# RWKV block at the end of a fused kernel: feed-forward rows mixed on GpSimd, and a rewritten last section

**Profiler page.** How to read it: one execution, slowest core, us unless ns; L and a number is a source line. 1 busy time by engine, 2 the same in 40 slices (tenths; PEclk the granted TensorE clock), 3 DMA queues, 4 the chain that set the end, 5 groups by cost and what they waited for, 6 DMA issues and landing times.

```text
span 973.0 us, 21447 instructions
## 1 busy us (share of the span) xinstructions
PE 935.8 (96%) x8296; PEld 788.4 (81%) x8296; DVE 590.3 (61%) x974; ACT 462.5 (48%) x1026; POOL 416.6 (43%) x572
## 2 busy tenths in 40 slices
PE   6999999989999999999999999999999999999998
PEld 4777777976789888898897888898888888678776
DVE  5899986778444443334464443334436756999883
ACT  3777875268443333333344334333332344566565
POOL 2164345867366233333166333333323862343231
PEclk9999999999999999999999999999999999999999
DMA  9100000310011111011101111011100200000000
GB/s 291 48 23 2 2 2 12 127 55 2 16 57 39 49 54 53 23 38 52 52 7 55 50 54 54 22 38 54 49 23 17 54 2 1 2 1 7 13 6 22
DMA packets 24146, 37.13 MB, mean 38 GB/s; under 512 B 4432, under 2 KB 16528, under 8 KB 23824
## 3 DMA queue, kind: packets, MB, share of 16 engines
q1 hardware_dynamic: 24080, 36.23, 12.2%
HBM read 35.17 MB, written 1.05 MB: 37 GB/s over the span
## 4 chain that ended last, share of the span: by engine, by line
PE 72%; DVE 11%; POOL 6%; issue 5%; ACT 4%; DMA 1%; SPq 0%; DVEq 0%; POOLq 0%; ACTq 0%
PE ps L1295 18%; PE ps L790 13%; PE ps L1312 9%; PE ps L1354 6%; PE ps L1962 5%; PE ps L1330 4%; PE ps L892 3%; PE ps L1340 2%; DVE sb L2490 2%; DVE sb L656 1%; POOL sb L837 1%; PE ps L421 1%; PE ps L2040 1%; POOL sb L839 1%; DVE sb L650 1%
## 5 line engine op out<-in xcount | busy, mean ns | idle before, releaser
L837 POOL TENSOR_TENSOR sb<-sb 128x256 fp32r<-128x256 f32 (+1 forms) x128 | 103.0, 804 | 279.1 <-DMA sb<-in_heads_a 142.5
L1295 PE MATMUL ps<-sb 128*128 128x512 f32 x768 | 187.8, 396 | 1.0 <-issue 1.0
L1295 PEld LDWEIGHTS ps<-sb 128*128 128x128 f32 x768 | 139.5, 188 | 33.0 <-ACT sb L1428 3.2
L790 PE MATMUL ps<-sb 128*128 128x256 f32 x1152 | 148.9, 286 | 0.2 <-DVE sb L938 0.2
L790 PEld LDWEIGHTS ps<-sb 128*128 128x128 f32 x1152 | 141.4, 191 | 2.4 <-issue 0.6
L839 POOL TENSOR_TENSOR sb<-sb 128x256 fp32r<-128x256 f32 (+1 forms) x128 | 115.4, 901 | 10.0
L1525 DVE SCALAR_TENSOR_TENSOR sb<-ps,sb 128x512 fp32r<-128x512 f32 x64 | 45.1, 747 | 96.3 <-ACT sb L1461 96.3
L1312 PE MATMUL ps<-sb 128*128 128x256 f32 x768 | 99.2, 285 | 0.4 <-DVE sb L1493 0.4
L1505 DVE TENSOR_REDUCE sb<-ps 128x8 f32<-128x520 f32 x32 | 22.4, 700 | 126.6 <-PE ps L1330 126.6
L1312 PEld LDWEIGHTS ps<-sb 128*128 128x128 f32 x768 | 95.0, 191 | 3.0 <-issue 0.9
L1428 ACT ACTIVATE sb<-ps,sb 128x512 f32<-128x512 f32 x64 | 43.8, 685 | 107.9 <-PE ps L1295 107.8
(11 more groups left out here) (221 smaller groups left out, 1655.2 us busy)
## 6 DMA issues: line engine op xcount, KB each, us to landing
sb<-in_heads_a SPq DMA_DIRECT2D x32, 386.0 KB, 3.1
sb<-in_heads_c SPq DMA_DIRECT2D x16, 256.0 KB, 3.6
sb<-in_heads_b SPq DMA_DIRECT2D x32, 128.0 KB, 3.0
sb<-in_mlp_a SPq DMA_DIRECT2D x16, 128.5 KB, 2.1
sb<-in_mlp_b SPq DMA_DIRECT2D x16, 128.0 KB, 2.1
sb<-in_w_r SPq DMA_DIRECT2D x1, 2048.0 KB, 7.6
sb<-in_encT SPq DMA_DIRECT2D x1, 1024.0 KB, 7.2
sb<-in_ctx SPq DMA_DIRECT2D x1, 1024.0 KB, 7.9
```

The costliest lines, as they stand in the source:

```text
L790: last = pe.matmul(m.acc(t), lhsT[x], rhs[w], start=opens and n == 0, stop=False, skip_group_check=True)
L837: pool.tensor_tensor(high, src, one, ALU.mult).then_inc(*G.did(name + "_high", u))
L1295: last = pe.matmul(m.ps[u][:, c, :], m.w_parts[u][w][:, (KD * q + k) * P:(KD * q + k + 1) * P], rows[x][:, k, c * 512:(c + 1) * 512], star ...
```

**Timings so far.**

| what | value |
| --- | --- |
| time, median of 3 runs | 977.78 us (975.96 to 978.29) |
| the profiled execution: time, span | 974.81 us, 973.0 us |
| TensorE busy, of the span | 935.8 us (96%) |
| VectorE (DVE) busy | 590.3 us (61%) |
| ScalarE (ACT) busy | 462.5 us (48%) |
| GpSimd (POOL) busy | 416.6 us (43%) |
| granted TensorE clock | 0.998 |
| gating of tile 7 by GpSimd (L2678) | starts 957.60 us, 0.74 us |
| last add of attention to x, tile 7 (L2543) | starts 959.56 us, 0.42 us |
| last operation (L2557) | starts 970.46 us, 0.42 us |

**Computes.**

```
x1  = x + (group_norm(scan output) * silu(xg @ Wg.T)) @ Wo.T
xc  = layer_norm(x1)
sx2 = concat([state[:, 0:1] - xc[:, :1], xc[:, :-1] - xc[:, 1:]], axis=1)   # row before minus row
xk2 = xc + sx2 * ffn_maa_k          # one factor a column
xr2 = xc + sx2 * ffn_maa_r
rr  = sigmoid(xr2 @ Wfr.T)          # receptance
kk  = square(relu(xk2 @ Wfk.T))     # keys
out = x1 + rr * (kk @ Wfv.T)
```

**Modification.** For tiles 0 to 4 GpSimd computes sx2, multiplies it by both factors and adds the rows (`ffn_mix`), into a new double buffer `xkr`; keys and receptance are then two terms each, with the unmixed weights. For tiles 5 to 7 (`TWO_TERMS`) the keys stay as they were, and for the receptance the rows and the rows before are copied side by side into `xkr`, by ScalarE (tile 5) or VectorE (tiles 6 and 7), so that one product covers 128 rows. For tile 7 the gating is done by VectorE in two halves and the last layer norm by VectorE's `bn_stats`, with one power on GpSimd. The orders of TensorE, ScalarE, VectorE and GpSimd in the last section change. The scaled weights go to buffers of their own.

```diff
@@ -1925,6 +1925,7 @@
 LAST = TILES - 1
 APART = (LAST - 2, LAST)
 LONE = range(LAST - 3, TILES)
+TWO_TERMS = range(LAST - 2, TILES)
 TILE_SIGNALS = ("a_state", "xa", "lora", "xx", "mixes", "mixed", "xm", "td1", "td", "td2", "rkvg", "rkv", "tanh",
                 "gate", "ew", "w", "ruk", "s0", "vrep0", "av0", "vrep1", "av1", "scan0", "scan1", "rs0",
                 "rs1", "o", "cv", "og", "centered", "square", "gsum", "gstd", "normed", "nT", "y",
@@ -1946,12 +1947,12 @@
     for sem, value in before:
         pool.wait_ge(sem, value)
     wide = lambda name, n: bc(m.cols(name), 2, [P, KD, n])
+    pool.tensor_tensor(m.headsum_u, bc(m.headsum[:, :], 1, [P, KD, P]), wide("u", P), ALU.mult)
     pool.tensor_tensor(m.wfks, m.wr[:, W_FK, :, :], wide("ffn_k", D), ALU.mult)
-    pool.tensor_tensor(m.wfrs, m.wr[:, W_FR, :, :], wide("ffn_r", D), ALU.mult)
-    pool.tensor_tensor(m.headsum_u, bc(m.headsum[:, :], 1, [P, KD, P]), wide("u", P), ALU.mult).then_inc(m.s_scaled, 1)
+    pool.tensor_tensor(m.wfrs, m.wr[:, W_FR, :, :], wide("ffn_r", D), ALU.mult).then_inc(m.s_scaled, 1)
     pool.wait_ge(m.s_scaled, 1)
-    pool.tensor_tensor(m.wr[:, W_FK, :, :], m.wr[:, W_FK, :, :], m.wfks, ALU.subtract)
-    pool.tensor_tensor(m.wr[:, W_FR, :, :], m.wr[:, W_FR, :, :], m.wfrs, ALU.subtract).then_inc(m.s_scaled, 1)
+    pool.tensor_tensor(m.wfk1, m.wr[:, W_FK, :, :], m.wfks, ALU.subtract)
+    pool.tensor_tensor(m.wfr1, m.wr[:, W_FR, :, :], m.wfrs, ALU.subtract).then_inc(m.s_scaled, 1)
 
 
 def rwkv_tensor(pe, m, ph, rows_split, before):
@@ -2089,7 +2090,7 @@
 
     @of_tile
     def attended(i):
-        pe.wait_ge(*done["gated"].at(i))
+        pe.wait_ge(*done["gated"].at(i + 1 if i == LAST else i))
         product(m.c0[:, 0:D], [(m.yT[:, k, :], m.wr[:, W_O, k, :]) for k in range(KD)]).then_inc(*done["wo"].did(i))
 
     @of_tile
@@ -2103,16 +2104,26 @@
             last = pe.transpose(m.key_bank(i)[:, k * P:(k + 1) * P], m.xn_last[i % 2][:, k * P:(k + 1) * P], m.ident[:, :])
         last.then_inc(*done["f_turned"].did(i))
 
-    ffn_parts = [(m.wr[:, W_FK, :, :], m.wr[:, W_FR, :, :], k, 1) for k in range(KD)]\
-        + [(m.wfks, m.wfrs, k, 0) for k in range(KD)]
+    ffn_parts = [(m.wfk1, m.wfr1, k, 1) for k in range(KD)] + [(m.wfks, m.wfrs, k, 0) for k in range(KD)]
+
+    def key_half(i, e):
+        return product(m.key_bank(i)[:, e * P:(e + 1) * P],
+                       [(wk[:, k, e * P:(e + 1) * P], m.xc[:, k, :, s:s + S]) for wk, _, k, s in ffn_parts])
 
     @of_tile
     def ffn_keys(i):
-        pe.wait_ge(*done["xc"].at(i))
-        pe.wait_ge(*done["f_state"].at(i))
+        if i in TWO_TERMS:
+            pe.wait_ge(*done["xc"].at(i))
+            pe.wait_ge(*done["f_state"].at(i))
+            key_half(i, 0)
+            if i == LAST - 1:
+                attended(LAST)
+            key_half(i, 1).then_inc(*done["kk_raw"].did(i))
+            return
+        pe.wait_ge(*done["xkr"].at(i))
         for e in range(KD):
             last = product(m.key_bank(i)[:, e * P:(e + 1) * P],
-                           [(wk[:, k, e * P:(e + 1) * P], m.xc[:, k, :, s:s + S]) for wk, _, k, s in ffn_parts])
+                           [(m.wr[:, W_FK, k, e * P:(e + 1) * P], m.xkr[i % 2][:, 0, k, :]) for k in range(KD)])
         last.then_inc(*done["kk_raw"].did(i))
 
     @of_tile
@@ -2121,11 +2132,13 @@
             pe.wait_ge(*done["mixed"].at(LAST))
         elif i in LONE:
             pe.wait_ge(*done["rr"].at(i - 1))
-        for n, (_, wr, k, s) in enumerate(ffn_parts):
-            for b in range(2):
-                last = pe.matmul(m.receive_bank(i)[b * S:(b + 1) * S, D:2 * D], m.xc[:, k, b, s:s + S], wr[:, k, :],
-                                 start=n == 0, stop=n == len(ffn_parts) - 1)
-        last.then_inc(*done["kk_rr"].did(i))
+        if i in TWO_TERMS:
+            pe.wait_ge(*done["xkr"].at(i))
+            product(m.receive_bank(i)[:, D:2 * D], [(m.xkr[i % 2][:, 1 - s, k, :], wr[:, k, :]) for _, wr, k, s in ffn_parts])\
+                .then_inc(*done["kk_rr"].did(i))
+            return
+        product(m.receive_bank(i)[:, D:2 * D],
+                [(m.xkr[i % 2][:, 1, k, :], m.wr[:, W_FR, k, :]) for k in range(KD)]).then_inc(*done["kk_rr"].did(i))
 
     @of_tile
     def ffn2(i):
@@ -2178,20 +2191,18 @@
     ffn_keys(LAST - 3)
     ffn_receive(LAST - 3)
     turn_ffn(LAST - 2)
+    warm(m.td_ps, 4)
+    ffn2(LAST - 3)
     turn_heads(LAST - 1)
-    ffn2(LAST - 3)
-    warm(m.td_ps, 3)
+    ffn_keys(LAST - 2)
     attended(LAST - 1)
-    ffn_keys(LAST - 2)
+    ffn_receive(LAST - 2)
     gather(LAST)
-    warm(m.td_ps, 3)
+    ffn2(LAST - 2)
     center(LAST)
     turn_ffn(LAST - 1)
-    ffn_receive(LAST - 2)
+    warm(m.td_ps, 3)
     turn_heads(LAST)
-    ffn2(LAST - 2)
-    warm(m.td_ps, 3)
-    attended(LAST)
     ffn_keys(LAST - 1)
     ffn_receive(LAST - 1)
     turn_ffn(LAST)
@@ -2278,17 +2289,31 @@
         for k in range(KD):
             last = act.activation(m.yT[:, k, :], m.c0[:, D + k * P:D + (k + 1) * P], ACT.Identity,
                                   bias=m.col("gn_b", k), scale=m.col("gn_w", k))
-        last.then_inc(*done["y"].did(i))
+            if i == LAST:
+                last.then_inc(*done["y"].did(i + k))
+        if i != LAST:
+            last.then_inc(*done["y"].did(i))
 
     @of_tile
     def ffn_rows(i):
         act.wait_ge(*done["f_turned"].at(i))
         if i >= 1:
-            act.wait_ge(*done["kk_rr"].at(i - 1))
+            act.wait_ge(*done["kk_rr" if i - 1 in TWO_TERMS else "xkr"].at(i - 1))
         for k in range(KD):
             last = act.activation(m.xc[:, k, :, 1:S + 1],
                                   m.key_bank(i)[:, k * P:(k + 1) * P].rearrange("p (b s) -> p b s", b=2), ACT.Identity, bias=m.col("r2_b", k), scale=m.col("r2_w", k))
         last.then_inc(*done["xc"].did(i))
+
+    def side_by_side(i):
+
+        rows = m.xc[:, :, :, :].rearrange("p k b s -> p (k b) s")
+        act.wait_ge(*done["xc"].at(i))
+        act.wait_ge(*done["f_state"].at(i))
+        act.wait_ge(*done["kk_rr"].at(i - 2))
+        for f, at in enumerate((1, 0)):
+            last = act.activation(m.xkr[i % 2][:, f, :, :].rearrange("p k (b s) -> p (k b) s", b=2), rows[:, :, at:at + S],
+                                  ACT.Copy)
+        last.then_inc(*done["xkr"].did(i))
 
     @of_tile
     def relu(i):
@@ -2388,26 +2413,25 @@
     std(LAST - 1)
     relu(LAST - 3)
     relu_square(LAST - 3)
+    ffn_rows(LAST - 2)
+    side_by_side(LAST - 2)
+    heads(LAST - 1)
     table(ACT.Tanh)
-    heads(LAST - 1)
-    ffn_rows(LAST - 2)
     receive(LAST - 3)
-    f_stats(LAST - 1)
     relu(LAST - 2)
     relu_square(LAST - 2)
+    receive(LAST - 2)
+    f_stats(LAST - 1)
     table(ACT.Sqrt)
     f_normed(LAST - 1)
     square(LAST)
     std(LAST)
+    ffn_rows(LAST - 1)
+    heads(LAST)
     table(ACT.Tanh)
-    heads(LAST)
-    ffn_rows(LAST - 1)
-    receive(LAST - 2)
-    f_stats(LAST)
-    f_normed(LAST)
     relu(LAST - 1)
+    relu_square(LAST - 1)
     receive(LAST - 1)
-    relu_square(LAST - 1)
     ffn_rows(LAST)
     relu(LAST)
     relu_square(LAST)
@@ -2556,6 +2580,39 @@
         vec.wait_ge(*done["rf"].at(i))
         vec.scalar_tensor_tensor(out=m.x[:, i, :], in0=m.rf[:, :], scalar=0.5, in1=m.x[:, i, :], op0=ALU.mult,
                                  op1=ALU.add).then_inc(*done["out"].did(i))
+
+    def gated_last():
+
+        for k in range(KD):
+            vec.wait_ge(*done["y"].at(LAST + k))
+            vec.wait_ge(*done["gate"].at(LAST))
+            vec.tensor_tensor(m.yT[:, k, :], m.yT[:, k, :], m.gate[LAST % 2][:, k * P:(k + 1) * P], ALU.mult)\
+                .then_inc(*done["gated"].did(LAST + k))
+
+    def norm_last():
+
+        a, i, own = LAST % 2, LAST, m.own_vec
+        mean, var, spread = m.mv[a][:, 1, 0:1], m.mv[a][:, 1, 1:2], m.rstd[a][:, 1:2]
+        vec.wait_ge(*done["x1"].at(i))
+        vec.wait_ge(*done["f_turned"].at(i - 2))
+        vec.bn_stats(m.stats[a][:, 1, :], m.x[:, i, :]).then_inc(*own.did("f_stats", i))
+        vec.wait_ge(*own.at("f_stats", i))
+        vec.bn_aggr(m.mv[a][:, 1, :], m.stats[a][:, 1, :]).then_inc(*own.did("f_mv", i))
+        vec.wait_ge(*own.at("f_mv", i))
+        vec.tensor_scalar(spread, var, EPS, None, ALU.add).then_inc(*done["f_eps"].did(i))
+        vec.wait_ge(*done["f_rstd"].at(i))
+        vec.tensor_scalar(m.xn_last[a][:, :], m.x[:, i, :], mean, m.rstd2[a][:, 1:2], ALU.subtract, ALU.mult)\
+            .then_inc(*done["f_xn"].did(i))
+
+    def side_by_side(i):
+
+        rows = m.xc[:, :, :, :].rearrange("p k b s -> p (k b) s")
+        vec.wait_ge(*done["xc"].at(i))
+        vec.wait_ge(*done["f_state"].at(i))
+        vec.wait_ge(*done["kk_rr"].at(i - 2))
+        for f, at in enumerate((1, 0)):
+            last = vec.tensor_copy(m.xkr[i % 2][:, f, :, :].rearrange("p k (b s) -> p (k b) s", b=2), rows[:, :, at:at + S])
+        last.then_inc(*done["xkr"].did(i))
 
```

(63 more changed lines are left out.)

**Outcome.** New time over old: 0.9953, so close to no change.

The kernel after takes 970.67 us (median of 7 runs, 969.41 to 973.11), the kernel before 975.96 us on the same chips (median of 7, 975.18 to 978.29). The ratio is 0.9953, with a 95% interval of 0.9942 to 0.9965: 0.47% faster, about 5 us. The profiled execution took 969.41 us, its span is 967.6 us.

The account below looks back on a forecast made before the run. The prediction took TensorE to bound the RWKV stage's slots of tiles 0 to 3; 7.4 - 3.8 = 3.6 us there plus 0.6 us at the end gave 4.2 us off 977.8, so 973.6 us, range 969.0 to 978.5 us.

Parts of the forecast that it names:

- TensorE sets the pace in the four slots and loses 1.84 us a tile: RWKV stage, tiles 0 to 3: halved key and receptance terms save TensorE 1.84 us a tile, at most 7.4 us.
- VectorE takes most of that back: Same four slots: VectorE, with about 7 us idle, costs 2.8 us plus 1 us for waits, leaving 3.6 us.
- GpSimd's mix mostly meets VectorE's reads from PSUM: Tiles 0 to 4: most new GpSimd products meet VectorE's PSUM reads, so only 0.7 us a tile was charged.
- Tile 4 lies where the scans set the pace and brings little: Tile 4, after the four slots: VectorE's scans set the pace there, so its shorter products bring little.
- The end gains 0.6 us net: Last section: earlier last norm output, less a later tile 7 gather and tile 6's receptance in TensorE's way, nets 0.6 us.
- the part behind the norm: Kernel's end: VectorE's statistics and half-wise gating bring the last norm's output about 1.3 us earlier.
- the later gather: Last section: tile 7's gather waits for tile 6's residual behind VectorE's last product, about 0.9 us later.
- The worst case of the forecast: Mix meets scans in full and delays keys: each slot and the gather cost 1 us more, 982.5 us; slower by over 0.3%: 0.11.

**Why the prediction was right, and which of its terms were off.**

The forecast was 973.6 us, 4.2 us or 0.43% faster, in a range of 969.0 to 978.5; the kernel takes 970.67 us, about 5.3 us less than before. The direction, the size and the range held. Of the 2.9 us between 973.6 and 970.67, 1.8 us come from the kernel before, which took 975.96 us on these chips where the forecast started from 977.78.

The main cause is that TensorE, which set the pace of the RWKV block's four full slots, has less work in them: with GpSimd's mixed rows, keys and receptance of a tile need two terms for four. With the mix made but the four terms kept, the kernel took 976.78 us and the four slots 75.92 us, as in the kernel before (976.34 us on that chip, and 75.46). With the two terms they took 69.44 us, and with two terms and no mix at all 68.89 us. Keeping the old last section and changing the slots alone gave 971.56 us; rewriting the last section alone gave 975.26 us, against 975.8 us before.

Point by point:

- *TensorE sets the pace in the four slots and loses 1.84 us a tile.* Right. With two terms and no mix, TensorE full, a middle slot went from 18.75 to 17.00 us, 1.75 us less. In the kernel after the stretch from the keys through the next projections went from 7.60 to 5.49 us, 2.11 us less, as the receptance is no longer cut into halves of 64 rows.
- *VectorE takes most of that back.* This is the term that was mis-sized: 3.8 us was charged, 2.8 for VectorE's work and 1 for waits, and 7.4 - 3.8 = 3.6 us was to be left. It was 6.0 us between starts of GpSimd's gating, 5.0 us between ends of VectorE's scans. VectorE's idle time was read well, about 7 us (6.5 and 5.9 us by the two marks), but its busy time grew by 0.44 us over the four slots and not by 2.8 (65.53 to 65.97 us), so nearly all its idle time could go: 0.47 us was left. The mix itself was priced well: with two terms and no mix VectorE was busy for 63.49 us, so the mix puts 2.5 us on it. What the forecast did not count is that GpSimd's new order takes 2.0 us off (65.53 to 63.49), as its 768-column product leaves the scans: they took 20.9 us for 25.2 in the kernel after, which nearly paid for VectorE's own product beside it (10.0 us for 6.8) and the closing sum (0.85 us for 0.42). The slot then ended where VectorE is full: 19.89 of 20 us busy, 17.4 us for the third slot instead of 18.75. That the gain needs the new order beside the short products is argued from these sums; no run had the short products with the old order.
- *GpSimd's mix mostly meets VectorE's reads from PSUM.* Right. The two 512-column steps ran beside products with a PSUM operand, which kept their 1.48 and 1.19 us. Removing the mix altogether shortened the four slots by 0.55 us between starts of the gating and by 1.09 us between ends of the scans.
- *Tile 4 lies where the scans set the pace and brings little.* It costs, on the way to tile 7's last scan: 17.73 us from tile 5's gating for 15.64 before. GpSimd's mix of tile 4 stood before the power of tile 5's norm, ScalarE's normalised rows waited 1.96 us for that, the squares waited behind them, and VectorE idled 1.65 us. The same two terms without the mix took 15.66 us there. With tile 4's mix moved behind the power it took 15.90 us, but the stretch to the norm did not get shorter (25.67 us for 25.39): then tile 4's keys were late, and the clock fell behind that wait.
- *The end gains 0.6 us net.* The terms named give less, 1.3 - 0.9 = 0.4 us, and another cost beside them. The rewritten end by itself did gain 0.65 us (37.07 to 36.42 us from tile 5's gating on), but that was luck: the part behind the norm gave 2.5 us for 1.3, and the part ahead of it cost 1.9 us for 0.9. Behind the norm the gating in halves gave 0.52 us and VectorE's norm 1.28 us (from tile 7's residual sum to the normalised rows, 3.23 to 1.95), together 1.8 us; the last products gave 0.72 us. With the mix ahead of it the end lost 0.53 us (37.07 to 37.60), or gained 0.62 us if the slots are taken to end with VectorE's scans (37.66 to 37.04). The missing term is tile 4's mix, the 2.1 us between tile 5's gating and tile 7's last scan. From that scan to the norm the kernel after takes 0.96 us more than before (6.70 to 7.66), close to the 0.9 us of the forecast for the later gather, but this too is no test of it: the end alone takes 2.34 us more there (9.04).

So the forecast was 2.4 us too low for the slots and 1.1 us too high for the end by the gating's marks, or 1.4 us too low and right for the end by the scans' marks. By either, the parts sum to some 5.5 us or a little more where 4.2 was forecast. The worst case of the forecast, each slot 1 us and the gather 1 us more, comes to 982.8 us, not the 982.5 that it gives.

In these rows the engine that starts first holds up the other. In the kernel after GpSimd's 768-column product ran from 911.92 to 914.11 us, and VectorE's product of two SBUF operands, started at 912.74, ended at 915.46, which is 1.35 us behind the end of GpSimd's, not far from the 1.48 us that it takes alone. GpSimd's bonus product, started at 914.07, then took 1.97 us where it takes 0.72 alone. The Trainium skill, "SBUF — State Buffer", section "Who interferes with whom", says that a VectorE instruction with two SBUF inputs contends with a GpSimd instruction that reads SBUF, that one with at most one such input, outside the 2-port modes, does not, and that the order of issue decides which of the two blocks. This trace agrees: 2.72 us for 1.48 alone with two SBUF inputs, 1.48 us unchanged with one from PSUM.

**What to carry to other kernels.**

Price work that goes to a nearly full engine against its idle time in the same slot, and look at what ends that idle time: waits for the engine that is being relieved vanish with the relief (here 5.94 us of idle time became 0.47). Count what a new order takes out of that engine's way as well as what it puts there. In an engine with a fixed order, what a long or waiting step costs is set by the small steps behind it (here a norm's power of 0.55 us), so place it behind whatever others wait for. When a pipeline's slots get shorter, the hand-written end behind it has to be looked at again: the old end lost 3.7 us to a change that was worth 6.0 us in the slots, both counted from the gating, and part of the 3.7 was a clock that fell when TensorE idled. Take two marks where an engine's order has changed: a stretch that gains by one can lose by the other.

**What the runs showed of the hardware that was not expected.**

The smallest instruction can be held for a whole large one. On GpSimd the last step of a norm, a product over 128 x 1 elements, took 0.19 us alone and 1.35 us where VectorE's sum over 1280 columns in SBUF (920.12 us, 1.48 us) had started ahead of it; timelines of the kernel after:

```profile
920.12 1.48 DVE L2479 TENSOR_TENSOR sb<-sb 128x1280 f32<-128x1280 f32 x1
...
920.30 1.35 POOL L2697 TENSOR_TENSOR sb<-sb 128x1 f32<-128x1 f32 x1
...
937.03 0.19 POOL L2697 TENSOR_TENSOR sb<-sb 128x1 f32<-128x1 f32 x1
```

The clock answered to a late GpSimd step. In the run that left out the mix and had GpSimd's copy of the state column a slot early, TensorE fell to 16.98 of 20 us busy, and in the next window the mean granted clock was 0.74 of the full 2.4 GHz, so part of it was spent at 1.2 GHz (windows of that run):

```profile
860.00:880.00 20.00, 16.98 (x136) 12.66 (x134) 16.27 (x23) 13.23 (x33) 6.24 (x12) 1.00 0.00 1
880.00:900.00 20.00, 18.54 (x123) 14.08 (x122) 13.21 (x15) 7.65 (x25) 5.33 (x9) 0.74 0.02 7
```

The kernel took 994.88 us, 24 us more than the kernel after. The two busy shares hide it: in the second window TensorE looks fuller (18.54 us) while it does fewer matmuls (123 for 136).

Shorter waits did the same. With the old last section kept, TensorE was busy for 0.32 us in the window from 937 to 939 us, and from 941 to 945 us the granted clock was 0.50. With tile 4's mix moved later, TensorE waited 1.45 us for it, and the 12 matmuls behind took 3.46 us where they took 2.02 at full clock.
